# Two-part expert steps, and the next pair's projection weights split in the second loop

**Trace summary.** The page is one execution under the profiler, slowest core; times in us unless marked ns, Lnnn a source line. Parts: engine busy times, 40 slices in busy tenths (PEclk is TensorE's granted clock), DMA queues, the critical chain, the costliest instruction groups (busy, mean ns, idle before and its releaser), DMA issues.

```text
span 1072.0 us, 16649 instructions
## 1 busy us (share of the span) xinstructions
PE 939.1 (88%) x5540; PEld 808.1 (75%) x5540; DVE 676.5 (63%) x1427; ACT 398.7 (37%) x1135; POOL 559.4 (52%) x460
## 2 busy tenths in 40 slices
PE   3878898999998899899989999988658699999997
PEld 3666786897887698677868877886547688886886
DVE  4868666556644664655566475564476487765687
ACT  2333631532442253235224432521236655553221
POOL 4100480785378168827854882762122776654760
PEclk9988999999999999999999999998868699999999
DMA  5300140652364056416524642622084266694441
GB/s 183 117 1 11 38 106 12 165 139 50 78 174 91 17 132 169 78 50 148 127 46 98 161 86 51 147 31 54 1 311 176 68 175 183 182 142 133 133 128 40
DMA packets 63924, 113.47 MB, mean 106 GB/s; under 512 B 10592, under 2 KB 38752, under 8 KB 63712
## 3 DMA queue, kind: packets, MB, share of 16 engines
q0 software_dynamic: 26624, 45.11, 22.5%
q1 hardware_dynamic: 37216, 67.27, 18.6%
HBM read 84.38 MB, written 27.97 MB: 105 GB/s over the span
## 4 chain that ended last, share of the span: by engine, by line
PE 66%; DVE 17%; issue 6%; POOL 5%; ACT 4%; DMA 2%; DVEq 0%; POOLq 0%
PE bank L627 13%; PE bank L681 7%; PE bank L714 6%; PE bank L689 5%; PE bank L1019 5%; PE bank L735 4%; PE bank L875 3%; PE bank L1032 3%; PE bank L850 2%; DVE pbd L1539 2%; PE bank L703 2%; PE bank L853 2%; PE bank L856 2%; PE bank L777 2%; PE bank L1009 2%
## 5 line engine op out<-in xcount | busy, mean ns | idle before, releaser
L497 POOL DMA_INDIRECT room<-xn_rows,idx x128 | 131.9, 1031 | 196.7 <-issue 164.1
L507 POOL DMA_INDIRECT y_sum<-y_sb,idx x128 | 191.0, 1493 | 61.3 <-issue 37.3
L575 POOL DMA_INDIRECT xn<-xn_rows,row_of x80 | 84.9, 1062 | 35.2 <-PE bank L1009 25.7
L681 PE MATMUL bank<-xgT,room 128*128 128x192 f32 x512 | 94.5, 328 | 0.0
L681 PEld LDWEIGHTS bank<-xgT,room 128*128 128x128 f32 x512 | 87.6, 192 | 5.1
L1488 DVE TENSOR_TENSOR masked<-bank,causal 128x256 f32<-128x256 f32 x128 | 53.6, 419 | 59.7 <-PE bank L735 59.1
L1449 DVE TENSOR_SCALAR y_sb<-bank,slot_w 96x256 f32<-96x256 f32 x128 | 55.8, 475 | 48.5 <-PE bank L689 48.5
L1168 ACT ACTIVATE th<-bank 128x512 f32<-128x512 f32 x32 | 19.1, 598 | 143.2 <-PE bank L627 143.2
L1019 PE MATMUL bank<-wres,room 128*128 x320 | 67.1, 333 | 0.3 <-ACT room L1266 0.3
L689 PE MATMUL bank<-room,hT_s 128*96 128x256 f32 x256 | 66.8, 384 | 0.0
L585 POOL DMA_INDIRECT room<-y_rows,slot_i x48 | 48.6, 1013 | 31.4 <-DMA y_rows<-xn 17.1
(11 more groups left out here) (296 smaller groups left out, 2514.4 us busy)
## 6 DMA issues: line engine op xcount, KB each, us to landing
room<-in_w SPq DMA_DIRECT2D x64, 384.0 KB, 3.5
wres<-in_w SPq DMA_DIRECT2D x4, 2560.0 KB, 20.3
y_rows<-room SPq DMA_DIRECT2D x48, 128.0 KB
wvg_sb<-in_wvg SPq DMA_DIRECT2D x8, 512.0 KB, 5.4
y_rows<-xn SPq DMA_DIRECT2D x32, 128.0 KB, 2.8
wqks_sb<-in_wqks SPq DMA_DIRECT2D x8, 384.0 KB, 4.6
wst<-in_wsw SPq DMA_DIRECT2D x8, 384.0 KB, 3.1
xn_rows<-xn SPq DMA_DIRECT2D x2, 1024.0 KB, 11.8
```

The source lines that it names most:

```text
L497: g.indirect_dma_start(xg[0:HC, n % RING, h, :], None, xn_rows, bass.IndirectOffsetOnAxis(ap=idx[0:HC, 2 * n + h:2 * n + h + 1], axis=0)). ...
L507: g.indirect_dma_start(y_sum, bass.IndirectOffsetOnAxis(ap=idx[0:HC, 2 * n + h:2 * n + h + 1], axis=0), y_sb[0:HC, n % RING, h, :], None, ...
L575: g.indirect_dma_start(bx[:, n % RX, :], None, xn_rows1, bass.IndirectOffsetOnAxis(ap=row_of[:, n:n + 1], axis=0)).then_inc(s_bx[n % RX], 16)
L681: last = mm(GU[:, gu * CAP:(gu + 1) * CAP], wex[:, n % RING, w:w + P], xgT[:, n % 2, k, :], start=k == 0, stop=k == KD - 1)
```

**Starting point.**

| what | value |
|---|---|
| median of 3 runs | 1077.32 us (1074.54 to 1077.95) |
| the profiled execution's own time | 1073.92 us |
| its span | 1072.0 us |
| granted TensorE clock, mean | 0.951 |
| TensorE matmul busy | 939.1 us (88%) |
| VectorE busy | 676.5 us (63%) |
| GpSimd busy | 559.4 us (52%) |
| ScalarE busy | 398.7 us (37%) |
| chain that ended last | TensorE 66%, VectorE 17%, GpSimd 5%, ScalarE 4% |

**Task.**

```python
q, k, v, s = (to_heads(xn @ W) for W in (Wq, Wk, Wv, Ws))     # 16 heads; s is clipped to -32..32
z = cumlogsumexp(s); p = exp(s - z); g = exp(z_before - z)
hk = hk * g + k * p;  ok = q . hk          # first recurrence over the tokens
pv = softmax(ok)
hv = hv * g + p * v;  ov = pv . hv         # second recurrence
o = ov * rsqrt(mean(ov ** 2) + eps) * g_norm_weight
gate = xn @ Wg
attn = (o * gate * sigmoid(gate)) @ Wo
for e in range(64):                        # moe: the 8 best experts of each token
    h = silu(xn @ w13[e][:128].T) * (xn @ w13[e][128:].T)
    moe += combine[:, e] * (h @ w2[e].T)
x = x + attn + moe
```

**Change tried.** The 66 steps become 132 parts, laid over the same 103 tiles. Part 0 of step i transposes the tokens of expert i, runs gate and up of expert i-1 and gathers ahead; part 1 runs down of expert i-2, adds results and reloads the ring. VectorE takes the slot weights ahead of the gate's product. The hi and lo halves are made for the next pair's v and gate weights, and for the s, k and q weights of the pair after it, with the casts after the last tanh of the middle stretch and the subtractions at tile 8 of GpSimd's order, which is the second loop's first; their loads move to match.

```diff
-    n = E0 + 2
-    places = [tiles[i * len(tiles) // n] for i in range(n)]
-    return {place: i for i, place in enumerate(places)}
+    n = 2 * (E0 + 2)
+    parts = {tile: [] for tile in tiles}
+    for j in range(n):
+        parts[tiles[j * len(tiles) // n]].append((j // 2, j % 2))
+    return parts
...
-    def step(self, s):
-
-        return STEP_AT.get((self.off, s))
+    def steps(self, s, part):
+
+        return [i for i, p in STEP_AT.get((self.off, s), ()) if p == part]
...
(sync: loads)
-                if not pair.last:
-
-                    sp.wait_ge(s_wl, pair.at(2, 1))
-                    sp.wait_ge(s_wqks, pair.at(16, 16))
-                    sp.dma_start(wqks_sb[:], wqks[pair.off + 1]).then_inc(s_wqks, 16)
-                if not pair.first:
-                    if pair.last:
-                        sp.wait_ge(s_wl, pair.at(2, 0))
-                    sp.wait_ge(s_wvg, pair.at(16, 0))
-                sp.dma_start(wvg_sb[:], wvg[pair.off]).then_inc(s_wvg, 16)
-                if not pair.first:
+                if pair.first:
+                    sp.wait_ge(s_wl, 1)
+                    sp.wait_ge(s_wqks, 16)
+                    sp.dma_start(wqks_sb[:], wqks[1]).then_inc(s_wqks, 16)
+                    sp.dma_start(wvg_sb[:], wvg[0]).then_inc(s_wvg, 16)
+                else:
                     sp.wait_ge(s_wos, pair.at(1, 0))
                     sp.wait_ge(s_wo, pair.at(16, 0))
                 sp.dma_start(wo_raw[:], wo[pair.off]).then_inc(s_wo, 16)
+                if pair.off + 1 < NP:
+                    sp.wait_ge(s_wl, pair.at(2, 2))
+                    sp.wait_ge(s_wvg, pair.at(16, 16))
+                    sp.dma_start(wvg_sb[:], wvg[pair.off + 1]).then_inc(s_wvg, 16)
+                if pair.off + 2 < NP:
+                    sp.wait_ge(s_wl, pair.at(2, 3))
+                    sp.wait_ge(s_wqks, pair.at(16, 32))
+                    sp.dma_start(wqks_sb[:], wqks[pair.off + 2]).then_inc(s_wqks, 16)
...
(GpSimd)
+            def split_weights(pair):
+                if pair.off + 1 < NP:
+                    split_lo(wvg_sb, wvg_hi, wvg_lo, pair.at(2, 4))
+                if pair.off + 2 < NP:
+                    split_lo(wqks_sb, wqks_hi, wqks_lo, pair.at(2, 5))
...
                     scale_wo(pair)
+                    split_weights(pair)
...
-                    if s == 3:
-                        split_lo(wvg_sb, wvg_hi, wvg_lo, pair.at(2, 2))
-                    if s == 5 and not pair.last:
-                        split_lo(wqks_sb, wqks_hi, wqks_lo, pair.at(2, 3))
-                    if i is not None and i + RING - 1 < E0:
-                        gather_tokens(i + RING - 1)
-                    if i is not None and i >= 3:
-                        add_results(i - 3)
+                    if s == TT:
+                        split_weights(pair)
+                    for i in pair.steps(s, 0):
+                        if i + RING - 1 < E0:
+                            gather_tokens(i + RING - 1)
+                    for i in pair.steps(s, 1):
+                        if i >= 3:
+                            add_results(i - 3)
...
(TensorE)
                 def expert_back(s):
-                    i = pair.step(s)
-                    if i is not None and i >= 2:
-                        down_s(i - 2)
-                    if i is not None and 1 <= i <= E0:
-                        gate_up_s(i - 1)
+                    for i in pair.steps(s, 0):
+                        if 1 <= i <= E0:
+                            gate_up_s(i - 1)
+                    for i in pair.steps(s, 1):
+                        if i >= 2:
+                            down_s(i - 2)
...
(ScalarE)
-                    if c == 1 and not pair.first:
-
-                        act.wait_ge(s_gfull, pair.at(NG, PRO))
-                        act.wait_ge(s_wvg, pair.at(16, 16))
-                        copy(wvg_hi[:], wvg_sb[:]).then_inc(s_wh, 1)
-                    if c == 3 and not (pair.first or pair.last):
-                        act.wait_ge(s_wqks, pair.at(16, 32))
-                        copy(wqks_hi[:], wqks_sb[:]).then_inc(s_wh, 1)
...
                     A(th[:, i % 2, :], G[n % 2][:], ACT.Tanh, scale=0.5).then_inc(s_th, 1)
+                if pair.off + 1 < NP:
+                    act.wait_ge(s_wvg, pair.at(16, 32))
+                    copy(wvg_hi[:], wvg_sb[:]).then_inc(s_wh, 1)
+                if pair.off + 2 < NP:
+                    act.wait_ge(s_wqks, pair.at(16, 48))
+                    copy(wqks_hi[:], wqks_sb[:]).then_inc(s_wh, 1)
...
(VectorE)
                 def expert_back(s):
-                    i = pair.step(s)
-                    if i is not None and i >= 2:
-                        expert_y(i - 2)
-                    if i is not None and 1 <= i <= E0:
-                        expert_h(i - 1)
-                    if i is not None and i < E0:
-                        keep_weights(i)
+                    for i in pair.steps(s, 0):
+                        if i < E0:
+                            keep_weights(i)
+                        if 1 <= i <= E0:
+                            expert_h(i - 1)
+                    for i in pair.steps(s, 1):
+                        if i >= 2:
+                            expert_y(i - 2)
```

More of the change, by code:

```diff
@@ L348, in body @@
                 sp.dma_start(wo_raw[:], wo[pair.off]).then_inc(s_wo, 16)
-                for s in range(2 * TT):
-                    i = pair.step(s)
[L351 to L355, removed]
+                if pair.off + 1 < NP:
[6 more added lines that the diff above has]
+                    sp.dma_start(wqks_sb[:], wqks[pair.off + 2]).then_inc(s_wqks, 16)
+                for s in range(2 * TT):
+                    for i in pair.steps(s, 1):
+                        if 2 <= i < E0 + 2 - RING:
+                            e = i - 2
+                            sp.wait_ge(s_ys, e + 2)
+                            sp.wait_ge(s_we[e % RING], experts_loaded(e))
+                            sp.dma_start(wex[:, e % RING, :], w0[e + RING]).then_inc(s_we[e % RING], 16)
             body(Pair(0))
@@ L747, in expert_front @@
                 def expert_front(s):
-                    i = pair.step(s)
-                    if i is not None and i < E0:
-                        tokens_T(i)
+                    for i in pair.steps(s, 0):
+                        if i < E0:
+                            tokens_T(i)
                 def expert_back(s):
-                    i = pair.step(s)
-                    if i is not None and i >= 2:
-                        down_s(i - 2)
-                    if i is not None and 1 <= i <= E0:
-                        gate_up_s(i - 1)
+                    for i in pair.steps(s, 0):
[4 more added lines that the diff above has]
+                            down_s(i - 2)
                 if pair.first:
@@ L1120, in expert_front @@
                 def expert_front(s):
-                    i = pair.step(s)
-                    if i is not None and i < E0:
-                        tokens_copied(i)
+                    for i in pair.steps(s, 0):
+                        if i < E0:
+                            tokens_copied(i)
                 def expert_back(s):
-                    i = pair.step(s)
-                    if i is not None and 1 <= i <= E0:
-                        silu_s(i - 1)
+                    for i in pair.steps(s, 0):
+                        if 1 <= i <= E0:
+                            silu_s(i - 1)
                 for c in range(TT):
```

**Estimate beforehand.** The prediction took TensorE to set the time in the pair loops, with 16.0 us of its waits to win. Gains of 5.5 and 5 us less two costs of 2 us gave 6.5 us, so 1070.5 us, range 1061 to 1082 us.

**Outcome.** The edit cost 2.7% of the run time.

The changed kernel takes 1105.95 us (median; 1104.44 to 1107.07) beside 1076.44 us for the kernel before (median of four runs each): ratio 1.0272, 95% interval 1.0240 to 1.0304. It is slower by about 29 us, outside the range that was predicted. The profiled execution after has a span of 1103.8 us, 31.8 us more than before.

A forecast was written before the change was run, and what follows sets the result against it.

The forecast's parts named there:

- GpSimd would enter the second loop about one step later: Pair's middle: GpSimd waits for the tanh, subtracts for 5.2 us, only then gathers, losing slack; counted as 2 us lost.
- The prediction's strongest rival: GpSimd's extra lateness outlasts its slack, stalling TensorE 2.6 us in each of six pairs: 1084 us; slower by over 0.3%: 0.19.
- The 5.5 us of waits for the low halves: Pair loops: with GpSimd's subtractions a pair ahead, TensorE finds wqks_lo ready; the whole 5.5 us counted as won.
- Half of the waits for VectorE's mask and for its ok: Pair loops: one part per tile shortens VectorE's work, so half of the mask and ok waits, 5 us, is won.
- The 2 us for the casts behind the last tanh: ScalarE's two casts, moved behind the last tanh, cost at most 0.3 us for each pair, 2 us in all.
- The prediction's sum: Over the kernel: 5.5 + 5 - 2 - 2 = 6.5 us won, so about 1070.5 us.

**Why the prediction was wrong.**

The main cause: GpSimd comes late with the gathers of the experts' tokens, and TensorE, which had never waited for them, waits 25.0 us, 7 times and up to 6.9 us, in the first loops; behind the long waits its clock falls to the lower level, and the same matmuls take 12.5 us longer over the kernel, 11.6 us of it in the first loops. With half of GpSimd's additions to memory left out, the changed kernel took 1061.22 us and the kernel before 1063.17 us: without the lateness nothing of the 29 us is left.

- That GpSimd would enter the second loop about one step later, with less slack in the next first loop, was foreseen, and priced at 2 us. That is the step that failed. It was the 25.0 us of waits plus the lower clock: 25.0 + 12.5 - 5.5 (the wait for the low halves of the s, k and q weights, which went) = 32.0 us, about the 31.8 us by which the span grew. The prediction's strongest rival named this very chain, with one stall of 2.6 us in each of six pairs and 1084 us. There were four stalls of 4.4 to 6.9 us and three of 0.4 us or less. The price left out that a long stall is followed by slow matmuls: in one first loop TensorE stood still for 4.4 us and then ran six microseconds at 0.51 of its clock, and the loop grew from 31.3 to 38.8 us. It also left out the loads: three of the four long stalls waited for a gather that took 5.7 to 6.7 us to land, against 1.8 us in quiet stretches; it now started just behind a burst of weight loads, some of them moved there by the change (DMA share 0.90 or more, against 0.28 or less). By an estimate from these times slow landing is about 13 of the 25.0 us; no run moves the loads alone, so their share of the loss stays open.
- The prediction charged the lateness only to the subtractions that make the low halves. With these, their casts and their weight loads moved, and each expert step still whole on one tile, the move cost nothing (1077.06 us, ratio 1.0014). The two-part steps alone, with the subtractions left in the first loop, cost 12 us (1089.08 us). They take slack from GpSimd too, which the prediction did not see: for one expert, number 53, the time from the end of its gather instruction to the use of its tokens fell from 13.3 us to 10.4 with the subtractions moved, to 7.5 with the two-part steps, and to 2.3 with both, where TensorE begins to wait. So two halves that cost 0 and 12 us cost 29 us together.
- Part of what the parts take is their order. On 14 tiles GpSimd gathers for the next step before it adds the last one's results, so that two additions meet and the second waits for the first to land; its waits for its own additions rose from 18.8 to 51.5 us. The Trainium skill, "DMA: Bandwidth & Descriptors", section "Rules for kernel authors", says why the wait can't simply go: an accumulating DMA must wait for the semaphore of an earlier one on the same bytes. No run here leaves that wait out. With GpSimd in order the time fell to 1100.10 us, with TensorE and VectorE in order as well to 1093.72 us, a second step that is not clear of the noise. What else of the parts makes GpSimd late was not settled. In the program's order two additions of one expert (3.2 us together) that stood ahead of the subtractions now stand behind them in pairs 1, 4 and 5; that was not tried.
- Waiting for the cast in the middle and the subtraction's own work count about alike: with the subtractions at the end of GpSimd's pair the kernel took 1093.32 us, with the wait kept and the work cut to 8 columns 1094.28 us.
- The 5.5 us of waits for the low halves were won as forecast: that wait is gone, and the middle stretches of pairs 2 to 6 fell from 177.6 to 170.0 us.
- Half of the waits for VectorE's mask and for its ok (the first recurrence's output), 5 us, was counted as won. The one ok wait of 2.0 us went; the mask wait stayed, 8.5 us before and 8.2 after. Even with half of the additions left out it falls only from 9.8 to 6.7 us, and those two kernels can't be told apart. Second loops took 157.6 us before and 158.0 after: spreading the steps made them even, not shorter, since TensorE is busy for 96% of them.
- The 2 us for the casts behind the last tanh don't show: the second loops are as long as before.
- The prediction's sum is slightly off as well: 1077.3 less 6.5 us is 1070.8, not 1070.5; nothing hangs on it.

The trace of before held the warning. GpSimd went from one second loop through the next first loop (478 to 552 us) with no pause over 2.8 us, about 6 us for each expert, and finished after TensorE. One expert's tokens (number 35) were already used 2.9 us after the end of their gather, and TensorE begins to wait at 2.3 to 2.7 us even where the gather lands quickly. An engine in that state is not off the path because nothing waits for it; it is off the path by its buffer's depth, and the prediction did not measure how much of that was left.

**What to carry to other kernels.**

For each producer with a ring of buffers, read the time between its last instruction and the consumer's first use, step by step, before anything is put in its queue or its order is changed: the smallest value, less the landing time under the transfers that will run beside it, is all that can be spent, and two harmless changes can spend it together. Where loads move too, look at what they will now run beside. A wait in the queue of an in-order engine delays everything behind it, whatever that is for. When a rearrangement is meant to shorten waits of 8.5 us out of 1077, first ask whether the stretch isn't already as long as the bounding engine's own work.

**What the runs showed of the hardware.**

A stall of TensorE costs more than its length. After 4.4 us of standing still the granted clock of the next six microseconds was 0.51, and eight matmuls of gate and up took 2.54 us, where they take 1.57 us after a wait of 0.25 us in the first loop of pair 4. The Trainium skill, "TensorE: Matmul & The Clock Gate", section "Part 1: The HAM clock gate (the "warmup" mystery)", describes these two levels, 1.2 GHz when idle and 2.4 GHz when busy; the 0.51 here agrees with it.

The gathers landed late where other transfers ran beside them: from the end of its instruction to the release of TensorE the gather for one expert took 1.78 us at a DMA share of 0.28, and that for another 6.67 us at 0.90, behind the loads of 1.9 MB of weights.

An addition by indirect DMA takes some microseconds to land, and in this kernel an expert's additions wait for those of the expert before: where they followed at once, GpSimd stood for 3.53 us; with the two gather instructions of an expert between them it stood for 0.30 us.
